# Half of the Wiq outputs by split matmuls with moving weights, with the first stage, the layer norm and the last stage reordered

## What was changed

Two of Wiq's four chunks become split chunks by outputs (`BY_OUT`), q is split into `q_hi` and `q_lo` for them, and their outputs are transposed back with four transposes. The sequence of chunks, of the splits and of the edge work is rearranged around them. The first stage sums five of eight tiles on VectorE and three on TensorE, with x loaded by two queues, fewer filler matmuls, and the small loads behind chunk 4 and chunk 9. The sum of x and bo moves from GpSimd to VectorE, the second half of Wo is computed in two quarters, and the gate's work moves relative to the hidden units. Declarations of semaphores and tiles are left out below.

```diff
-STATIONARY = ((WQ, 0), (WQ, 1)) + tuple((m, i) for m in (WIQ, WIK) for i in range(4))
+STATIONARY = ((WQ, 0), (WQ, 1), (WIQ, 2), (WIQ, 3)) + tuple((WIK, i) for i in range(4))
 HALF_FIRST = (WK, WV, WIV, W1)
-BY_OUT = ((WQ, 2), (WQ, 3))
+BY_OUT = ((WQ, 2), (WQ, 3), (WIQ, 0), (WIQ, 1))
...
-ORDER += [(WK, 0), (WK, 1), (WIQ, 0), (WK, 2), (WIQ, 1), (WK, 3), (WV, 0), (WIK, 0)]
+ORDER += [(WK, 0), (WK, 1), (WK, 2), (WIQ, 0), (WK, 3), (WIQ, 1), (WV, 0), (WIK, 0)]
...
-EARLY = (2, 3, 4, 5, 7, 9, 10, 12, 32, 33, 34, 35)
+EARLY = (2, 3, 4, 5, 6, 7, 8, 9, 10, 12, 32, 33, 34, 35)
...
-WARM = 8
-WARM_2 = 4
+WARM = 6
+SUM_TILES = 5
...
+        q_parts = sb("q_parts", [P, 2, KT, N], F32R)
+        q_hi, q_lo = q_parts[:, 0], q_parts[:, 1]
...
+        late = [acc[(len(WHOLE) + i) % ACC] for i in range(ACC)]
+        nat_bank = {(WQ, 1): aux[3], (WIQ, 0): aux[2], (WK, 0): stat, (WK, 1): aux[3], (WV, 0): stat, (WV, 1): stat, (WIV, 0): late[0],
+                    (WIV, 1): late[1], (WO, 0): late[2], (WO, 1): stat, (W1, 0): late[0], (W1, 1): late[1],
+                    (W2, 0): late[2], (W2, 1): stat}
...
+        WO_QUARTERS = ((stat, 0, HALF // 2), (late[0], HALF // 2, HALF))
...
-            sp.dma_start(x_sb[:, :, :], xT).then_inc(x_landed, 16)
+            sp.dma_start(x_sb[:, 0:SUM_TILES, :], xT[:, 0:SUM_TILES, :]).then_inc(x_landed, 16)
...
+                if c == 4:
+                    sp.dma_start(cols_sb[:, :, :], cols).then_inc(cols_landed, 16)
+                    sp.dma_start(erow[:, :], edge_rows).then_inc(rows_landed, 16)
+                    sp.dma_start(ecol[:, :, :], edge_cols).then_inc(edges_landed, 16)
+                if c == 9:
+                    sp.dma_start(tw[:, 0, :], type_weights.to_broadcast([N, TYPES])).then_inc(tw_landed, 16)
...
-            pool.memset(warm[:, :], 0.0).then_inc(warm_ready, 1)
-            pool.memset(mean_w[:, :], 1.0 / D).then_inc(const_done, 1)
+            pool.memset(mean_w[:, :], 1.0 / D).then_inc(mean_w_ready, 1)
...
+            pool.wait_ge(rows_landed, 16)
+            pool.tensor_copy(erow_b, erow).then_inc(rows_ready, 1)
...
-            pool.wait_ge(xn_landed, 32)
-            pool.tensor_tensor(x1[:, :], x1[:, :], hid[:, :], ALU.add).then_inc(xb_ready, 1)
...
-            act.dma_start(cols_sb[:, :, :], cols).then_inc(cols_landed, 16)
-            act.dma_start(ecol[:, :, :], edge_cols).then_inc(edges_landed, 16)
-            act.dma_start(erow[:, :], edge_rows).then_inc(rows_landed, 16)
-            act.dma_start(tw[:, 0, :], type_weights.to_broadcast([N, TYPES])).then_inc(small_landed, 16)
-            act.dma_start(br_sb[:, :], br.to_broadcast([N, EXPERTS])).then_inc(small_landed, 16)
-
-            act.wait_ge(centered, 2)
+            act.dma_start(x_sb[:, SUM_TILES:KT, :], xT[:, SUM_TILES:KT, :]).then_inc(x_rest_landed, 16)
+
+            act.wait_ge(centered, 4)
...
+            early_split_hi(5)
+            act.wait_ge(rstd_n_ready, 1)
+            natural_out(WQ, 1, q_nat)
+            early_split_hi(6)
+
+            act.wait_ge(rows_ready, 1)
+            for i, (made, count) in enumerate(((evac, 2), (q_tiles_ready, 1))):
+                act.wait_ge(made, count)
+                act.copy(quad(q_hi, i), quad(q, i)).then_inc(q_hi_ready, 1)
+            out_split_hi(7)
...
-            early_split_hi(5)
-            act.wait_ge(rstd_n_ready, 1)
-            natural_out(WQ, 1, q_nat)
-            early_split_hi(7)
             natural_out(WK, 0, k_nat)
-
...
+            early_split_hi(8)
+            out_split_hi(9)
+            act.wait_ge(qT_done, 1)
+            natural_out(WK, 1, k_nat)
...
-            early_split_hi(9)
             early_split_hi(10)
-            act.wait_ge(qT_done, 1)
-            natural_out(WK, 1, k_nat)
+            act.wait_ge(chunk_done, ORDER.index((WIQ, 1)) + 1)
+            act.wait_ge(kT_done, 1)
+            act.copy(cut(nat, 0), nat_bank[WIQ, 0][0:N, :]).then_inc(iq_nat, 1)
...
+            act.dma_start(br_sb[:, :], br.to_broadcast([N, EXPERTS])).then_inc(small_landed, 16)
...
+            early_split_hi(33)
             act.wait_ge(logits_ready, 1)
             act.activation(gate[:, :], logit[:, :], ACT.Exp, bias=ntop[:, :]).then_inc(gate_exped, 1)
             act.activation(ntop[:, :], ntop[:, :], ACT.Gelu)
-            early_split_hi(33)
-            act.wait_ge(gateT_done, 1)
-            act.copy(gateT, aux[3][STACK_ROWS, 0:N]).then_inc(gateT_out, 1)
-            first_half_hi(34)
             gelu(0)
             gelu(1)
             hidden_hi(0)
+            act.wait_ge(gateT_done, 1)
+            act.copy(gateT, aux[3][STACK_ROWS, 0:N]).then_inc(gateT_out, 1)
             hidden_hi(1)
+            first_half_hi(34)
             gelu(2)
+            gelu(3)
             second_half_hi(34)
-            gelu(3)
...
+            dve.memset(warm[:, :], 0.0).then_inc(warm_ready, 1)
             dve.wait_ge(x_landed, 16)
-            dve.tensor_reduce(part[:, 0], x_sb[:, :, :].rearrange("p t n -> p n t"), axis=AX_X, op=ALU.add)\
+            dve.tensor_reduce(part[:, 0], x_sb[:, 0:SUM_TILES, :].rearrange("p t n -> p n t"), axis=AX_X, op=ALU.add)\
                 .then_inc(part_ready, 1)
             dve.wait_ge(mean_done, 1)
-            for i in range(2):
-                dve.tensor_tensor(quad(xc, i), quad(x_sb, i), stat[:, 0:N].unsqueeze(1).to_broadcast([P, KG, N]),
+            for i in range(4):
+                dve.tensor_tensor(pair_of(xc, i), pair_of(x_sb, i), stat[:, 0:N].unsqueeze(1).to_broadcast([P, PER, N]),
...
-            dve.wait_ge(rows_landed, 16)
-            dve.tensor_copy(erow_b, erow).then_inc(rows_ready, 1)
-
-            dve.wait_ge(edges_landed, 16)
...
+            def edge_codes():
+
+                dve.wait_ge(edges_landed, 16)
+                then(dve.tensor_copy(ecol_f[:, :, :], ecol[:, :, :]))
+
...
+            dve.wait_ge(const_done, 7)
...
+            early_split_lo(4)
+            dve.wait_ge(cols_landed, 16)
             evacuate(0)
             evacuate(1)
-            early_split_lo(4)
+            edge_codes()
             early_split_lo(5)
             query_tiles()
-            early_split_lo(7)
+            for i in range(2):
+                dve.wait_ge(q_hi_ready, i + 1)
+                dve.tensor_tensor(quad(q_lo, i), quad(q, i), quad(q_hi, i).bitcast(F32), ALU.subtract)\
+                    .then_inc(q_lo_ready, 1)
+            early_split_lo(6)
+            out_split_lo(7)
+            early_split_lo(8)
             count_later()
-            evacuate(6)
-            early_split_lo(9)
+            out_split_lo(9)
             key_tiles(0)
-            evacuate(8)
             early_split_lo(10)
             key_tiles(1)
             one_hot_sources()
+
+            dve.wait_ge(iqT_done, 1)
+            dve.tensor_tensor(quad(q2, 0), quad_psum(aux[0]),
+                              bias[:, 2, 0:KG].unsqueeze(2).to_broadcast([P, KG, N]), ALU.add).then_inc(iq_ready, 1)
...
+            def first_residual(done, count, to, first, end, i):
+
+                dve.wait_ge(done, count)
+                dve.scalar_tensor_tensor(x1[:, first:end], to[0:N, first % HALF:first % HALF + end - first], 1.0,
+                                         x1[:, first:end], ALU.mult, ALU.add, accum_out=x1_sum[:, i:i + 1])\
+                    .then_inc(x1_ready, 1)
...
+            dve.wait_ge(xn_landed, 32)
+            for i in range(2):
+                dve.tensor_tensor(cut(x1, i), cut(x1, i), cut(hid, i), ALU.add).then_inc(xb_ready, 1)
             normalise(2)
...
-            dve.wait_ge(xb_ready, 1)
-            first_residual(0)
-            first_residual(1)
+            dve.wait_ge(xb_ready, 2)
+            first_residual(chunk_done, ORDER.index((WO, 2)) + 1, nat_bank[WO, 0], 0, HALF, 0)
+            first_residual(quarter_done, 1, stat, HALF, 3 * HALF // 2, 1)
             dve.wait_ge(x1_ready, 2)
-            then(dve.tensor_scalar(x1_mean[:, :], x1_sum[:, 0:1], x1_sum[:, 1:2], 1.0 / D, ALU.add, ALU.mult))
+            then(dve.tensor_tensor(x1_sum[:, 3:4], x1_sum[:, 0:1], x1_sum[:, 1:2], ALU.add))
+            first_residual(chunk_done, ORDER.index((WO, 3)) + 1, late[0], 3 * HALF // 2, D, 2)
+            dve.wait_ge(x1_ready, 3)
+            then(dve.tensor_scalar(x1_mean[:, :], x1_sum[:, 3:4], x1_sum[:, 2:3], 1.0 / D, ALU.add, ALU.mult))
...
+            split_lo(31)
+            gate_logits()
             first_half_lo(32)
+            gate_weights()
             hidden(0)
             hidden(1)
+            gate_split()
             second_half_lo(32)
             hidden_lo(0)
...
-                to = nat_bank[m, 1][0:N, PER * P * (i % 2):PER * P * (i % 2 + 1)]
+                to = nat_bank[m, i // 2][0:N, PER * P * (i % 2):PER * P * (i % 2 + 1)]
...
-            pe.wait_ge(const_done, 8)
+            pe.wait_ge(mean_w_ready, 1)
+            pe.wait_ge(x_rest_landed, 16)
+            for kt in range(SUM_TILES, KT):
```

(150 more changed lines are left out.)

## The program it belongs to

```python
xn = layernorm(x)
q, k, v = xn @ wq.T + bq, xn @ wk.T + bk, xn @ wv.T + bv
q2 = heads(q @ wiq.T + biq)          # 16 heads of 64
k2 = heads(k @ wik.T + bik)
v2 = heads(v @ wiv.T + biv)
attn = softmax(q2 @ k2.T / 8 + edge_mask)
x = x + (attn @ v2) @ wo.T + bo
xn = layernorm(x)
gate = softmax_of_top2(xn @ Wr + br)                 # 8 experts
h = gelu(xn @ W1[e] + b1[e])
x = x + sum_e gate[e] * (h @ W2[e] + b2[e])
```

## Where the time went without the edit

| what | value |
|---|---|
| time, median of 3 runs | 137.1 us (136.97 to 137.4) |
| the profiled execution's own time | 137.67 us |
| its span in the trace | 135.9 us |
| TensorE busy | 130.4 us (96%) |
| VectorE busy | 102.3 us (75%) |
| ScalarE busy | 81.7 us (60%) |
| one half chunk in ScalarE's copy (L414), mean | 1050 ns |
| one half chunk in VectorE's subtraction (L680), mean | 1232 ns |
| TensorE clock granted, all 40 slices | full |

### Profiler output for the unedited kernel

The page is one execution under the profiler, slowest core; times in us unless marked ns, Lnnn a source line. Parts: engine busy times, 40 slices in busy tenths (PEclk is TensorE's granted clock), DMA queues, the critical chain, the costliest instruction groups (busy, mean ns, idle before and its releaser), DMA issues.

```text
span 135.9 us, 2223 instructions
## 1 busy us (share of the span) xinstructions
PE 130.4 (96%) x863; PEld 104.3 (77%) x863; DVE 102.3 (75%) x171; ACT 81.7 (60%) x129; POOL 30.9 (23%) x47
## 2 busy tenths in 40 slices
PE   5799999999999999999999999999999999989992
PEld 2389989788886988997998977676766787658881
DVE  0574899889734597878498568898897998969871
ACT  0340989379504205556973367979893898978700
POOL 7300999999000000000007400000000060000000
PEclk9999999999999999999999999999999999999999
DMA  3999999999999999998999999999987000000012
GB/s 123 420 275 425 424 427 417 422 424 424 415 415 422 359 316 422 412 412 364 370 258 312 424 424 424 419 419 350 364 289 284 0 5 0 0 0 0 0 38 83
DMA packets 6573, 40.04 MB, mean 295 GB/s; under 512 B 1226, under 2 KB 1418, under 8 KB 1956
## 3 DMA queue, kind: packets, MB, share of 16 engines
q1 hardware_dynamic: 5664, 38.54, 72.0%
q10 hardware_dynamic: 900, 1.37, 4.1%
HBM read 39.51 MB, written 0.39 MB: 294 GB/s over the span
## 4 chain that ended last, share of the span: by engine, by line
PE 89%; ACT 3%; DMA 2%; DVE 2%; issue 1%
PE acc L886 27%; PE acc L911 8%; PE acc L914 8%; PE acc L913 8%; PE stat L911 6%; PE stat L914 6%; PE stat L913 6%; PE aux L971 3%; DMA q<-xT 2%; PE aux L927 2%; ACT w_hi L398 1%; PE aux L929 1%; PE aux L928 1%; PE aux L911 1%; PE aux L914 1%; PE aux L913 1%
## 5 line engine op out<-in xcount | busy, mean ns | idle before, releaser
L675 DVE TENSOR_TENSOR w_lo<-ring,w_hi 128x2048 fp32r<-128x2048 f32 x14 | 32.0, 2295 | 4.1 <-ACT w_hi L398 4.1
L398 ACT CAST w_hi<-ring 128x2048 fp32r<-128x2048 f32 x14 | 26.2, 1903 | 0.0
L371 POOL TENSOR_SCALAR hid_all<-x_all,ecol_f,code 128x96 bf16<-128x96 f32 x12 | 19.9, 1666 | 0.0
L911 PE MATMUL acc<-w_hi,a_hi 128*96 128x512 f32 x40 | 16.2, 406 | 0.0
L914 PE MATMUL acc<-w_hi,a_lo 128*96 128x512 f32 x40 | 15.8, 394 | 0.0
L913 PE MATMUL acc<-w_lo,a_hi 128*96 128x512 f32 x40 | 15.7, 393 | 0.0
L886 PEld LDWEIGHTS acc<-k,ring 128*128 128x128 f32 x128 | 14.8, 192 | 0.2
L886 PEld LDWEIGHTS acc<-q,ring 128*128 128x128 f32 x128 | 14.8, 192 | 0.2
L886 PE MATMUL acc<-q,ring 128*128 128x96 f32 x128 | 14.9, 274 | 0.0
L886 PE MATMUL acc<-k,ring 128*128 128x96 f32 x128 | 14.9, 275 | 0.0
L376 POOL TENSOR_TENSOR x_all<-x_all,hid_all 96x1024 f32<-96x1024 f32 x1 | 4.2, 4221 | 38.3 <-DMA hid_all<-bo 38.3
(11 more groups left out here) (186 smaller groups left out, 241.4 us busy)
## 6 DMA issues: line engine op xcount, KB each, us to landing
ring<-weights SPq DMA_DIRECT2D x36, 1024.0 KB, 11.1
q<-xT SPq DMA_DIRECT2D x1, 384.0 KB, 3.4
x_all<-x ACTq DMA_DIRECT2D x1, 384.0 KB, 6.8
hid_all<-bo ACTq DMA_DIRECT2D x1, 384.0 KB, 8.2
b_all<-b ACTq DMA_DIRECT2D x1, 384.0 KB, 9.5
out<-v2n_all SPq DMA_DIRECT2D x1, 192.0 KB, 2.1
out<-v2n_all SPq DMA_DIRECT2D x2, 96.0 KB, 1.7
b_all<-b ACTq DMA_DIRECT2D x3, 32.0 KB
```

The costliest lines, as they stand in the source:

```text
L371: last = pool.tensor_scalar(dst_hot[:, c], iota_f[:, :], ecol_f[:, 1, c:c + 1], code[:, c:c + 1], ALU.is_equal, ALU.mult)
L398: act.copy(w_hi[:, parts_of(c)], ring[:, c % RING]).then_inc(hi_done, 1)
L675: dve.tensor_tensor(w_lo[:, parts_of(c)], ring[:, c % RING], w_hi[:, parts_of(c)].bitcast(F32), ALU.subtract).then_inc(lo_done, 1)
L911: nc.tensor.matmul(out_, hi[:, kt], w_hi[:, parts_of(c), i, first:end], start=(m != W2 and kg == 0 and i == 0), stop=False)
```

## Measured

The kernel now needs 3.6% more time.

The changed kernel takes 142.13 us, median of 4 executions (141.54 to 142.93), beside 137.25 us before. The ratio is 1.036, with a 95% interval of 1.0314 to 1.0406. Medians are over all executions and ratios over undisturbed ones, so the two can differ a little.

A forecast was written before the change was run, and what follows sets the result against it. The prediction took TensorE, busy nearly the whole span, to bound the kernel: 137.1 us, plus 1.8 for a late chunk 11, less 1.0 in the tail, gives 137.9 us, range 135.5 to 139.7.

The forecast's parts named there:

- The loads: Strongest way to the other side: loads land early, splits keep ahead, chunk 11 starts near 44, 134.7 us; faster given 0.29.
- the hole: VectorE before chunk 9: idles some 2.3 us as ScalarE's copy of chunk 8 stands behind key copies and K's first half.
- the counting: VectorE in front of chunk 9: 3.5 us of edge counting was to hold TensorE again.
- chunk 0 would start about 1.5 us sooner: First stage: shorter sums and fewer filler matmuls start chunk 0 about 1.5 us sooner than 7.98.
- the term for the stage up to chunk 11: Chunks 2 to 10 wait on splits: chunk 11 starts at 47.2 us instead of 45.38, adding 1.8 us.
- chunk 6 started at 29.49 where the forecast had 28.5: Split stage: VectorE was to hold chunk 6 until about 28.5 us, and K's first half waits for that chunk.
- The gain of 1.7 us for two chunks: Wiq chunks split by outputs: 2.87 us each against 3.74 stationary, 1.7 us for two, less about 0.3 for four transposes.
- The tail: Last stage: gives back 1.0 us, about 0.9 from the gelu and about 0.1 from the shorter last residual.
- the shorter last residual: Part of the tail term: the shorter last residual gives back about 0.1 us.
- the 0.9 us for the gelu: Last stage: gelu no longer stands behind the 0.94 us copy, giving back about 0.9 us.

## Looking back

### Why the prediction was wrong

The changed kernel took 142.13 us, 3.6% more than before. The prediction was 137.9 us with a range up to 139.7: slower was right, the size was not. The loss was six times the 0.8 us of the forecast.

**The main cause.** Splitting half of Wiq put nine chunks in a row (2 to 10) on VectorE's and ScalarE's splits, and the sequence written for those engines made TensorE wait: 0.89, 1.27 and 2.35 us ahead of chunks 6, 7 and 9, beside 0.98 us ahead of chunk 5 that the reordered first stage makes by itself. With Wiq stationary again and all other reorders kept, the ratio to the kernel before was 0.996 instead of 1.036. With the same work in another order (ScalarE's copies of chunks 8 and 10 earlier, VectorE's splits of chunks 9 and 10 ahead of its 3.5 us of counting edges) it was 1.006. So 0.030 of the 0.036 are that order and what hangs on it, the half clock included; the added split work is not too much for VectorE. With the edge rows cast on VectorE and the key matmuls moved ahead of chunk 6 as well, the same Wiq split ran at a ratio of 0.989.

**What the forecast had.** The loads were not what held TensorE: ScalarE had copied chunk 5 by 21.54 us, and VectorE came to it at 24.30. The forecast said that VectorE would open a hole because ScalarE's copy of chunk 8 stood behind the key copies, and that the counting would hold chunk 9. Both were there: the hole was 3.05 us (forecast 2.3), and chunk 9 waited 2.35 us. It also said that chunk 0 would start about 1.5 us sooner than at 7.98. It started 0.8 us sooner, at 7.18; chunk 2 started 2.03 us sooner, of which 0.75 were the key matmuls moved to a later place, so about 1.3 us came from the first stage.

**The step that failed** is the term for the stage up to chunk 11: the forecast had that chunk at 47.2 us, 1.8 us late. It started at 50.89, 5.51 us late. Three parts were missing:

- The clock. Behind the wait of 2.35 us the granted clock fell to half, 1.2 GHz, from 43.4 to 46.8 us, and chunk 9 took 4.44 us where chunk 7, the other Wiq chunk, took 2.88. The sum had no such term. Filler matmuls in that wait kept the clock full, brought chunk 9 to 2.9 us and the time to 140.66 us.
- GpSimd's cast of the edge rows. It ran from 17.02 to 19.93 us and one half split of VectorE, begun at 18.81, took 2.20 us instead of 1.2. That made the wait ahead of chunk 5 and put VectorE's later splits back; chunk 6 started at 29.49 where the forecast had 28.5. With the cast on VectorE in its idle time the half split took 1.23 us, the wait was gone and chunk 6 started at 28.59. The Trainium skill, page SBUF — State Buffer, section SBUF: two separate sides, says that VectorE and GpSimd share one pair of ports as an exclusive lock, and that a VectorE operation with two inputs in SBUF can be blocked by a GpSimd operation that reads SBUF. The trace agrees: the half split ends 1.08 us after the cast does, about the length of one such split.
- The key copies. The first Wiq chunk writes a PSUM bank that the key matmuls had just filled, so it waited 1.27 us for ScalarE to empty it: the last of the three copies ends at 34.41 us and the chunk starts at 34.51. The forecast placed the copies in ScalarE's sequence but not in TensorE's. With the key matmuls ahead of chunk 6, in the kernel with the better order and the cast on VectorE, the wait was 0.36 us and chunk 11 started 0.76 us sooner (44.77 instead of 45.53).

The gain of 1.7 us for two chunks was also taken too large: 3.74 us is a stationary chunk to the end of its last matmul, and from start to start it is 3.5, so the two chunks give 1.3.

The 5.51 us add up as follows: 5.49 us of waits, 1.56 of half clock, 0.75 of key matmuls and 0.33 of transposes, less 2.03 of earlier start and 1.3 of Wiq, make 4.8 of the 5.51 us. The other 0.7 us are not measured. An estimate gives most of them: in an unbroken row a matmul of 512 columns lasts 0.39 us and the next starts after 0.23, and each of the four waits loses such an overlap of up to 0.16 us.

**The tail** was forecast to give back 1.0 us and gave 0.5: the lateness fell from 5.51 us at chunk 11 to 5.42 at chunk 28 and 4.98 at the first matmul behind the hidden units. The stretch up to chunk 28, with the shorter last residual in it, gave the 0.1 forecast for that. The step that failed here is the 0.9 us for the gelu: it started only 0.6 us sooner relative to chunk 28. GpSimd's power for the second norm, which the gate's logits wait for, takes longer than before the change; its row after the change comes first, the one from before behind it:

```profile
115.34 4.75 POOL L399 TENSOR_TENSOR rstd_n<-rscr_n,mhalf 96x1 f32<-96x1 f32 x1 [74.07 <-DVE rscr_n L864]
```

```profile
109.92 2.55 POOL L379 TENSOR_TENSOR rstd_n<-rscr_n,mhalf 96x1 f32<-96x1 f32 x1 [33.48 <-DVE rscr_n L817]
```

VectorE's split of chunk 31 now runs back to back with that of chunk 30 in front of the logits, from 115.17 to 119.65 us, and the power ends only behind both, at 120.09. Before, one split ran beside it, from 109.76 to 112.04, and it ended at 112.47. The power was 4.75 us in all six other kernels with the new order too. Putting that split back alone was not tried, so its share of the tail is not shown.

### What to carry to other kernels

Before work is moved from TensorE's own path to one that two other engines must prepare, write down when each prepared piece is ready in the sequence those engines run, and put all that is not needed yet (here 3.5 us of counting) behind the pieces that TensorE wants next. Price a wait of TensorE as the wait and possibly a stretch at half clock behind it: here the waits were 0.9 to 2.35 us, and one stretch of 3.4 us at half clock cost about 1.5 us more. A bank that is reused puts its emptying on the path: fill it where TensorE has other work to do next.

### What the runs showed of the hardware

- The granted clock fell to half from 43.4 to 46.8 us, behind a wait of 2.35 us, and, with the cast of the edge rows moved from GpSimd to VectorE, behind a wait of 1.27 us (0.50 from 34 to 36 us). With VectorE's and ScalarE's splits in the better order besides, waits of 0.88 and 1.27 us left it full in the profiled execution, while three of that kernel's ten executions had a mean granted clock of 0.988 or 0.963. The wait just before does not decide it alone; a kernel with such waits may lose the clock in one place or another, and in some executions only.
- A GpSimd cast of 2 x 1536 elements took 2.91 us, where VectorE took 0.94 for it before the change. Half of that is waiting: in the changed kernel and the three others measured with this cast on GpSimd it began at 16.75 to 17.02 us, amid four half splits that VectorE runs back to back, and ended 1.40 to 1.41 us after VectorE had started on the next operation behind them. So about 1.4 us are the cast itself (an estimate). VectorE's next half split then took 2.20 us in each and ended 1.07 to 1.09 us behind the cast: first VectorE held GpSimd, then GpSimd held VectorE.
- GpSimd gives way to subtractions that VectorE runs back to back. Its equal one-hot operations took 0.68 us each in the changed kernel while VectorE idled (33.4 to 35.4 us), and up to 2.82 beside two half splits; before the change one took 6.13 us, beside five subtractions in a row. Its 96x1 power took 0.56 us with VectorE idle, 2.55 beside one whole split and 4.75 beside two.
